# Two fused attention layers: the first cross attention's score products take 64 rows of the array instead of 128

### Which function is being tuned?

```python
# layer 0
x = layernorm(tgt);  tgt = tgt + block_sparse_causal_self_attention(x)
x = layernorm(tgt)
q = (x @ wq.T + bq)          # (B, 1024, 16 heads, 16)
k = (ctx @ wk.T + bk)        # (B, 77, 16 heads, 16)
v = (ctx @ wv.T + bv)
p = softmax(einsum('bhqd,bhkd->bhqk', q, k) / sqrt(16))
tgt = tgt + einsum('bhqk,bhkd->bhqd', p, v) @ out_w.T + out_b
x = layernorm(tgt);  x = tgt + relu(x @ ff_w1.T + b1) @ ff_w2.T + b2
# layer 1
Q = x;  out = cross_attention(Q, ctx, ctx, mask) @ Wo + bo + Q
return layernorm(out) * ln_g + ln_b
```

### What was edited?

Each score product of the first cross attention takes, as weights and as moving data, only the 64 rows that hold its four heads. The products of neighbouring banks so lie in different row halves of the array. The duration that the planner assumes for such a product is set to 0.3 instead of 0.5 us; the planner's order of all engines in the tile stage follows from it.

```diff
@@ tile_ops
-        cross("0", t, ("act", "CAQ", t, 0), 0.5)
+        cross("0", t, ("act", "CAQ", t, 0), 0.3)
@@ tensor engine, SC0
                             if s == "SC0":
-                                pairs = [(q0T[:, i // 2, :], K0[:, i // 2, i % 2 * BC:(i % 2 + 1) * BC])]
+                                r = slice(i % 2 * 64, i % 2 * 64 + 64)
+                                pairs = [(q0T[r, i // 2, :], K0[r, i // 2, i % 2 * BC:(i % 2 + 1) * BC])]
```

### Where does the old version spend its time?

How to read it: one execution, slowest core, us unless ns; L and a number is a source line. 1 busy time by engine, 2 the same in 40 slices (tenths; PEclk the granted TensorE clock), 3 DMA queues, 4 the chain that set the end, 5 groups by cost and what they waited for, 6 DMA issues and landing times. The chain is left out here.

```text
span 1916.0 us, 28878 instructions
## 1 busy us (share of the span) xinstructions
PE 1668.4 (87%) x9738; PEld 1118.3 (58%) x9738; DVE 1034.5 (54%) x2072; ACT 957.3 (50%) x2807; POOL 253.7 (13%) x441
## 2 busy tenths in 40 slices
PE   7766599789999799779998799789998899889986
PEld 5553144367887534358886433368886533478875
DVE  4554577175555477176555386176555575345543
ACT  3524056565543256566543256566543266555542
POOL 2011010031111110121111200131110200111111
PEclk9877599899999799899999799899999899889997
DMA  6346420040410110050400200050400300000000
GB/s 214 165 171 136 76 97 2 12 105 8 86 23 6 61 57 2 14 111 1 101 8 9 101 15 3 13 111 1 102 7 9 113 2 3 2 1 1 7 9 9
DMA packets 64439, 94.45 MB, mean 49 GB/s; under 512 B 8215, under 2 KB 58444, under 8 KB 61436
## 3 DMA queue, kind: packets, MB, share of 16 engines
q1 hardware_dynamic: 64294, 92.55, 18.1%
HBM read 59.64 MB, written 32.83 MB: 48 GB/s over the span
## 5 line engine op out<-in xcount | busy, mean ns | idle before, releaser
L1294 DVE TENSOR_REDUCE mxp<-bank 128x1 f32<-128x512 f32 (+3 forms) x608 | 379.1, 659 | 175.2 <-PE bank L975 136.0
L1170 ACT ACTIVATE U<-bank 128x512 f32<-128x512 f32 (+3 forms) x768 | 323.3, 495 | 203.9 <-PE bank L1003 150.7
L1238 ACT ACTIVATE prob<-bank,neg 128x77 f32<-128x77 f32 x1024 | 248.4, 342 | 132.4 <-DVE neg L1381 130.1
L973 PE MATMUL bank<-KS,QS 128*128 128x512 bf16 (+3 forms) x768 | 234.6, 350 | 64.2 <-DMA KS<-scr_parts 35.6
L1000 PE MATMUL bank<-QS,KS 128*128 128x512 bf16 (+3 forms) x768 | 211.3, 334 | 43.3 <-issue 16.9
L1247 ACT COPY probT<-bank 128x512 f32<-128x512 f32 (+1 forms) x192 | 97.9, 521 | 221.3 <-PE bank L1105 220.3
L973 PEld LDWEIGHTS bank<-KS,QS 128*128 128x128 bf16 x768 | 76.6, 102 | 223.3 <-DVE mxp L1294 130.2
L1343 DVE TENSOR_TENSOR cur<-bank,cur 128x256 f32<-128x256 f32 x128 | 54.2, 423 | 269.1 <-PE bank L1055 268.8
L942 POOL TENSOR_SCALAR norms<-norms 128x1 f32<-128x1 f32 x120 | 29.0, 242 | 1262.2 <-DVE norms L1339 1261.6
L1381 DVE TENSOR_REDUCE neg<-bank 128x4 f32<-128x308 f32 x256 | 120.9, 474 | 91.0 <-PE bank L1055 87.9
L1014 PE MATMUL bank<-U,V 128*17 128x512 f32 (+3 forms) x1536 | 160.4, 491 | 0.0
(11 more groups left out here) (169 smaller groups left out, 2475.5 us busy)
## 6 DMA issues: line engine op xcount, KB each, us to landing
scr_parts<-U SPq DMA_DIRECT2D x32, 384.0 KB, 2.8
QS<-scr_parts SPq DMA_DIRECT2D x32, 256.0 KB, 5.2
KS<-scr_parts SPq DMA_DIRECT2D x32, 256.0 KB, 4.9
cur<-in_x SPq DMA_DIRECT2D x5, 1024.0 KB, 5.9
scr_VW<-c_VW SPq DMA_DIRECT2D x4, 1280.0 KB
VW<-scr_VW SPq DMA_DIRECT2D x4, 1280.0 KB, 13.1
scr_A<-c_A SPq DMA_DIRECT2D x4, 1232.0 KB
A<-scr_A SPq DMA_DIRECT2D x4, 1232.0 KB
```

The source lines that it names most:

```text
L973: last = pe.matmul(o[:, c:c + w], QS[:, h, i * P:(i + 1) * P], KS[:, h, k0:k0 + w], start=True, stop=not diag)
L1170: act.activation(probs[:, k % 2, hd, n0:HALF], sT_ps[n % 3][:, n0:HALF], ACT.Exp).then_inc(exp_done, 1)
L1238: last = act.activation(prob[k][:, h * M:(h + 1) * M], sc_ps[i][:, r * M:(r + 1) * M], ACT.Exp, bias=neg16[:, k, h:h + 1])
L1294: return dve.reduce_max(mxp[:, part, hd:hd + per, i], o[:, 0:per * w].rearrange("p (h n) -> p h n", h=per), AX.X)
```

### What were the times without the change?

| | |
|---|---|
| time, median of 3 runs | 1918.4 us (1918.19 to 1920.83) |
| span of the profiled execution | 1916.0 us |
| PE busy | 1668.4 us, 87% |
| PEld busy | 1118.3 us, 58% |
| DVE busy | 1034.5 us, 54% |
| ACT busy | 957.3 us, 50% |
| POOL busy | 253.7 us, 13% |
| four busiest groups of PE, by source line | L1055, L973, L1000, L1014 |

### Did it help?

About level: a run takes 0.3% more time than it did.

The kernel became a little slower: 1921.91 us (median of 20 runs, 1915.62 to 1927.64) against 1916.32 us for the kernel before (median of 20, 1908.88 to 1923.67). The ratio is 1.003, with a 95% interval of 1.0019 to 1.0041. The forecast was 1910 us, faster.

The account below looks back on a forecast made before the run. TensorE was taken to bound the tile stage; about 8 to 20 us of overlap, against a new order worth a few us either way and some lost hidden weight load, left 8 us net: 1910 us, range 1896 to 1925.

Parts of the forecast that it names:

- what bounds the stage: Tile-by-tile stage: TensorE bounds it, busy 158.08 of 160 us, so time taken from its stream mostly comes off the end.
- half the rows save nothing by themselves, and the gain is overlap: 128 score products: each still streams 308 columns in two passes, 0.52 us a bank; gain only from neighbours in different halves.
- The analogy that the prediction drew: Value products: eight 512-column records take 0.98 us, serial ones several times that; row halves should overlap like column groups.
- how many banks are adjacent: Score banks inside tiles: 32 to 45 of 96 boundaries adjacent, 0.26 to 0.52 us each, about 8 to 20 us gained.
- what a lone half-row bank costs: Isolated score products: may lose some hidden weight load; if each exposes it, 0.12 us times 128, 15 us.
- its way to slower: Score products: hardly any pair overlaps and each exposes its weight load, 15 us, giving 1934; slower by over 0.2%: 0.23.
- the size of the order's part: All engines, four batches: estimate 0.3 for 0.5 us draws a new order, worth a few us either way.

### Why was the prediction wrong?

**The main cause.** Two parts of the change worked against each other, and the loss (28 us for the half rows in the new order) was larger than the gain (24 us for the order). With the half rows alone, in the old order of operations, the kernel took 1953.5 us against 1917.2 (ratio 1.0207). With the planner's new order alone and all 128 rows it took 1892.8 us (0.9886). Together they gave 1921.9 against 1916.3 us (1.003, 1.0019 to 1.0041). The half rows lose because TensorE pays at each change between full-row and half-row products: around a lone score bank (one score product, of 0.52 us) the weight loads of the bank and of the next product no longer start ahead of their matmuls under the one that runs. That costs 0.09 us before the bank starts, 0.20 us on the bank and 0.10 us on the product behind it, 0.39 us in all. In the changed kernel 97 of 128 score banks stand alone. The new order gains because it puts the first row-maximum products of the next batch behind the landing of their keys.

**Right: what bounds the stage.** The prediction took TensorE as the bound of the tile stage, so that time taken from its stream, or added to it, shows in the total. It does, roughly: the changes read in the stream come to 39 us for the half rows in the old order, where 36 to 40 were measured, and to 20 us for the banks placed back to back, where 19 were. For the half rows in the new order they come to 34 us and 28 were measured; what absorbed the rest stays open.

**Right: half the rows save nothing by themselves, and the gain is overlap.** With a tile's four banks placed back to back, half rows in alternating halves gained 19 us (1907.4 to 1887.9 us), and four banks took 1.24 us instead of 2.07. With all four in the same half there was nothing to gain: 2.27 us for a group, and 0.7% slower than with all rows. A pair hides a whole bank (two cost 0.72 us, like one), the upper end of what the prediction allowed per boundary between adjacent banks (0.26 to 0.52 us). But of four adjacent banks only two are hidden, as the third adds 0.52 us again. The analogy that the prediction drew, with value products that run together in four column groups of the array, held in this.

**Wrong: how many banks are adjacent.** The prediction estimated 32 to 45 adjacent boundaries of 96, from a single tile in which one of three was, and 8 to 20 us of gain from them (its own figures, 45 at 0.52 us, give 23). In the old order only the first tile of each looped batch has adjacent banks, one pair; the others stand in the last batch, which has no next batch's products mixed in. A bank can be written again only when the exponentials of ScalarE have read it, and the planner fills the time with other products. The old order has 11 boundaries and the new one 18. By the measured lengths (0.52 us hidden by a pair or a group of three, 1.03 us by a group of four) the overlap in the changed kernel gives back 7 us. This was the step that turned the sign, with the next one.

**Wrong: what a lone half-row bank costs.** The prediction had this as its way to slower, by the right mechanism, at 0.12 us per product and 1934 us in all, and took only an unpriced share of it into its own sum. The 0.12 us came from a group of value products in self attention, from its start to the next product's start, so it leaves out what falls ahead of a group and behind it, and it was scaled from another shape. A switch into half rows and back costs 0.39 us, or 0.34 us where two short transposes follow (0.27 us instead of 0.22). In the changed kernel the 97 lone banks pay 36 us and the 13 groups of two to four 5 us; less the 7 us of overlap that is 34 us. In the old order the 107 lone banks pay 40 us and the 10 groups 4; less 5 us of overlap that is 39 us, where 36 were measured by the medians and 40 by the ratio. These sums are estimates from the lengths above.

The Trainium skill bears on both sides. Its page TensorE: Matmul & The Clock Gate, section Why this matters for your kernels, says that small-K products placed in distinct row groups run concurrently; that holds here for 64 rows, with two banks in 0.72 us. And its page TensorEngine Tiling (Array Packing), section Key Properties, says that a change of the tiling mode drains the TensorE; the rows here agree, with 0.39 us for the two changes around a lone bank. What the prediction failed to weigh is that half rows used for one product at a time pay both changes and never get the concurrency.

**Wrong: the size of the order's part.** The prediction gave the planner's new order "a few us either way". It was worth 24 us. In the kernel before TensorE waited 35.6 us in five places for the transfers of KS, the keys of the row maxima, and three of these, of 6.2, 6.6 and 5.9 us, lay one in each looped batch. Behind each the granted clock was 0.50 for some 4 us: a score bank took 1.03 us there instead of 0.52. In the stretch from 850 to 870 us the granted clock was 0.83 before and 1.00 after. Moving only the first two row-maximum products some 20 operations back in the old order, with all else as before, took the kernel from 1922.0 to 1899.7 us (0.9881), nearly all that the new order brought. The row was there to be read before: the page shows 35.6 us for DMA KS in the idle time of L973, and the prediction did not ask where these waits stand nor whether the order could move them.

### What carries over to other kernels?

Half-row products pay when products in different halves stand next to each other in TensorE's stream; one at a time they cost more than full rows, here 0.39 us for a bank of 0.52 us between long products. So count the neighbours in the real order over the whole kernel, not in one tile, before splitting rows, and make the order group them: with four banks back to back and alternating halves this kernel took 1887.9 us, though the grouping alone, with all rows (1907.4 us), was slower than the new order without it (1892.8 us), so that little is left over that one (ratios 0.984 and 0.989 to the kernel before, with intervals that overlap). And when a cost estimate of a planner changes with the code, time both parts alone: here one constant was worth 24 us and hid a loss of 28 to 36 us.

### What was not expected of the hardware?

- The price of a switch lies in three places, measured from start to start: 0.09 us before the half-row bank starts, whatever stands ahead of it, 0.20 us on the bank, and on the product behind it 0.10 us (query projection, feed-forward) or 0.05 us (two transposes). A product between two lone banks shows both of the outer parts: a feed-forward product takes 1.92 us between two banks, 1.83 behind one, and 1.73 among full-row banks.
- Two half-row banks of two float32 records each, in different halves, take 0.72 us, no more than one; three take 1.23 and four 1.24. Overlap comes in pairs, one bank for each half.
- A wait of 6.63 us in a busy stage costs more than itself: for about 4 us after it the granted clock was 0.50, and a bank took 1.03 us to the next start instead of 0.52.
